# Unread bf16 products on TensorE in the waits of an attention preparation and in its first four slots

### What is the reference?

```python
# retention block, 2 layers, 8 heads of 16, on X (32, 256, 128)
for i in range(LAYERS):
    Y = _msr(_layernorm(X, ln1_w[i], ln1_b[i]), Wq[i], Wk[i], Wv[i], ...) + X
    h = _layernorm(Y, ln2_w[i], ln2_b[i])
    X = gelu(h @ ffn_w1[i] + ffn_b1[i]) @ ffn_w2[i] + ffn_b2[i] + Y
x = _layernorm(x + X)
...
# attention with 32 heads of 4, then one of 8 experts, no exchange between tokens of two sequences
q, k, v = xn @ wq, xn @ wk, xn @ wv
p = softmax(einsum('bqhd,bkhd->bhqk', q, k) / sqrt(4))
o = einsum('bhqk,bkhd->bqhd', p, v).reshape(B, S, D) @ wo + x
y = gelu(o @ w1[e] + b1[e]) @ w2[e] + b2[e]
x = _layernorm(x + y)
```

### What was edited?

A bf16 copy of 384 columns of the feed-forward weights is made once by GpSimd, after the third pack of weights has arrived. TensorE multiplies 128 of these columns with the other 256 into the bank that later takes the attention's output, and nobody reads the results. It does so 10, 14 and 14 times in front of three waits of the first unit's preparation, 24 times in front of the wait for the stacked rows of slot 0, and 4 times after each of the four steps of slots 0 to 3 (64 in all).

```diff
+IDLE = {"q": 10, "k": 14, "v": 14, "first": 24, "step": 4}
...
+        warm = sb("warm", [P, P + L], BF16)
...
# prepare(u, k), TensorE
                 if k == 2:
                     pe.wait_ge(xh_done, u + 1)
                     turn(b, lambda c: xh_a[:, c], x_turn)
+                for at, name in ((3, "q"), (5, "k"), (7, "v")):
+                    if u == 0 and k == at:
+                        idle(IDLE[name], PV_BANK)
...
# a_ready(a, j), TensorE
                 if (s, t, j) == (0, 0, 0):
+                    if u == 0:
+                        idle(IDLE["first"], PV_BANK)
                     pe.wait_ge(a_stacked[0], (u + 1) * (16 * TERMS))
                     pe.wait_ge(a_stacked[1], (u + 1) * (16 * TERMS))
...
+            def idle(n, out):
+
+                pe.wait_ge(warm_set, 1)
+                for _ in range(n):
+                    nc.tensor.matmul(out[:, 0:L], warm[:, 0:P], warm[:, P:], start=True, stop=True)
...
# slot(i), TensorE
                         if i < SLOTS:
                             a_half(i, f, half)
+                    if T < 0:
+                        idle(IDLE["step"], PV_BANK)
...
# GpSimd
                     if tuple(at) == (1, 0, ROOT_1):
                         set_ones(0)
+                        pool.wait_ge(loaded[2], 16)
+                        nc.gpsimd.tensor_copy(warm[:], w["w1"][:, 0, 0:P + L]).then_inc(warm_set, 1)
```

More of the change, by code:

```diff
@@ L291, in build @@
         x_in = [sem(f"x_in_{u}") for u in range(2)]
-        padded, ones_set = sems("padded ones_set")
+        padded, ones_set, warm_set = sems("padded ones_set warm_set")
         x1_ready = sem("x1_ready")
```

### Where does the old version spend its time?

How to read it: one execution, slowest core, us unless ns; L and a number is a source line. 1 busy time by engine, 2 the same in 40 slices (tenths; PEclk the granted TensorE clock), 3 DMA queues, 4 the chain that set the end, 5 groups by cost and what they waited for, 6 DMA issues and landing times.

```text
span 314.0 us, 5322 instructions; the slowest of 8 cores (304.6 to 314.0 us)
## 1 busy us (share of the span) xinstructions
PE 243.2 (77%) x2056; PEld 142.4 (45%) x2056; DVE 191.2 (61%) x415; ACT 140.2 (45%) x262; POOL 65.9 (21%) x125
## 2 busy tenths in 40 slices
PE   0769996589699994897349888788787888788691
PEld 0335775457355783565122332433333343335581
DVE  2595855542477746556429854578898897810334
ACT  1031124043032043243400656588878878887320
POOL 4640000331100003113394112202112111211022
PEclk9988999599899997699855565789999999997978
DMA  6910000000000000000340012301100100200101
GB/s 161 316 60 0 3 2 0 0 2 0 0 1 2 0 3 0 0 2 0 87 114 0 4 50 55 97 2 15 21 2 11 28 0 5 34 0 11 26 17 50
DMA packets 6096, 9.26 MB, mean 29 GB/s; under 512 B 744, under 2 KB 5288, under 8 KB 5944
## 3 DMA queue, kind: packets, MB, share of 16 engines
q1 hardware_dynamic: 5976, 8.87, 10.8%
q0 software_dynamic: 96, 0.07, 0.2%
HBM read 4.21 MB, written 0.52 MB: 15 GB/s over the span
## 4 chain that ended last, share of the span: by engine, by line
PE 51%; DVE 23%; ACT 8%; issue 5%; DMA 4%; SPq 3%; POOL 3%; POOLq 0%; DVEq 0%; ACTq 0%
PE bank L639 10%; PE bank L623 8%; PE bank L485 6%; DVE mx L1056 6%; PE bank L450 5%; PE bank L438 5%; ACT prob_a L795 4%; PE bank L472 4%; PE bank L549 3%; DVE xh L183 2%; DVE xh_a L183 2%; POOL rstd L177 2%; DMA pack<-first 2%; ACT pv_s L805 2%; DVE bn L163 2%
## 5 line engine op out<-in xcount | busy, mean ns | idle before, releaser
L1056 DVE TENSOR_REDUCE mx<-bank 128x2 f32<-128x512 f32 x128 | 80.9, 685 | 28.8 <-PE bank L605 27.9
L795 ACT ACTIVATE prob_a<-bank 128x512 f32<-128x512 f32 x128 | 71.2, 609 | 20.9 <-PE bank L623 20.9
L605 PE MATMUL bank<-k_rows,q_rows 32*128 32x256 bf16 x256 | 45.4, 310 | 4.9 <-DMA k_rows<-part_a 3.7
L623 PE MATMUL bank<-q_less,k_rows 32*128 32x256 bf16 x256 | 37.4, 292 | 14.3 <-ACT prob_a L795 7.1
L639 PE MATMUL bank<-prob_a,v_ones 128*8 128x256 f32 x512 | 38.2, 422 | 1.0 <-ACT prob_a L795 0.9
L623 PEld LDWEIGHTS bank<-q_less,k_rows 32*128 32x128 bf16 x256 | 11.7, 94 | 42.5 <-ACT prob_a L795 27.2
L1001 DVE TENSOR_TENSOR scratch<-bank,pack 128x512 f32<-128x512 f32 x32 | 20.2, 684 | 13.1 <-PE bank L438 12.8
L175 POOL TENSOR_TENSOR var<-mv,eps 128x4 f32<-128x4 f32 x10 | 2.0, 199 | 118.7 <-DVE mv L168 118.7
L605 PEld LDWEIGHTS bank<-k_rows,q_rows 32*128 32x128 bf16 x256 | 15.7, 98 | 11.7 <-DVE mx L1056 6.8
L639 PEld LDWEIGHTS bank<-prob_a,v_ones 128*8 128x8 f32 x512 | 11.5, 94 | 18.0 <-issue 9.3
L895 POOL CAST m_part<-mx 128x16 bf16<-128x16 f32 x16 | 4.1, 256 | 72.1 <-DVE mx L1056 72.1
(11 more groups left out here) (127 smaller groups left out, 402.7 us busy)
## 6 DMA issues: line engine op xcount, KB each, us to landing
q_rows<-part_a SPq DMA_DIRECT2D x12, 128.0 KB, 2.4
k_rows<-part_a SPq DMA_DIRECT2D x12, 128.0 KB, 2.4
pack<-third SPq DMA_DIRECT2D x1, 1286.0 KB, 13.4
pack<-second SPq DMA_DIRECT2D x1, 901.0 KB, 10.5
pack<-fourth SPq DMA_DIRECT2D x1, 835.0 KB, 14.9
pack<-first SPq DMA_DIRECT2D x1, 580.0 KB, 6.0
x<-x SPq DMA_DIRECT2D x2, 256.0 KB, 5.3
att_d<-pv_s SPq DMA_DIRECT2D x16, 32.0 KB
```

The source lines that it names most:

```text
L605: m = nc.tensor.matmul(A_BANK[(a * QUADS + j) % 3][:, i * L:(i + 1) * L], q_rows[u][rows_of(j), t, q0:q0 + P], k_rows[u][rows_of(j), t, s ...
L623: m = nc.tensor.matmul(B_BANK[place["exp", T, f] % RING][:, i * L:(i + 1) * L], k_rows[u][rows_of(j), t, k0:k0 + P], q_less[T // MT % 2][r ...
L795: nc.scalar.activation(prob_a[T % 2][:, b_head(f)].rearrange("p k q -> p (k q)"), B_BANK[place["exp", T, f] % RING][:], ACT.Exp, scale=AE ...
L1056: nc.vector.tensor_reduce(mx[a // TILES][:, :, a % TILES, j], A_BANK[(a * QUADS + j) % 3][:].rearrange("p (q k) -> p q k", q=2), AX.X, ALU.max
```

### How long did it take before?

| | |
|---|---|
| time, median of 2 runs | 317.99 us (311.68 and 324.3) |
| profiled execution | 316.21 us, its span 314.0 us on the slowest core, core 2 |
| spans of the eight cores | 304.6 to 314.0 us |
| mean granted TensorE clock of the cores | 0.876 to 0.902 |
| busy share on core 2 | PE 77%, PEld 45%, DVE 61%, ACT 45%, POOL 21% |

### What did the forecast say?

With the passes overlapping, PE at 1.2 GHz was taken to bound the slowest core. Of 10.6 us recoverable by a full clock, 7 were booked, less 1 for the steps: 6 off 316.2 us, about 310, between 304 and 317.

### Did it help?

Slower: a run takes 4.1% more time than it did.

The kernel with the change takes 329.25 us in the median against 317.37 us for the kernel before; the ratio is 1.041 (95% interval 1.034 to 1.048). It is slower.

The account below looks back on a forecast made before the run.

Parts of the forecast that it names:

- the change can gain only through the granted clock: Whole kernel: the added work sits where TensorE idles, so any gain must come from the granted clock.
- the preparation loses the clock: First unit's preparation, slowest core: PE busy 1.12 us of 3, clock falls from 1.00 to 0.85, then stays at 0.5.
- About 1 us of the last wait stays empty: Wait ahead of slot 0, 3.75 us before the change: its fillers leave about 1 us of TensorE idle.
- The price of a step: Slots 0 to 3: four fillers and two products take 0.65 us at full clock against VectorE's 0.61, costing 1 us over 16 steps.
- The 0.11 us taken for a filler: All filler rows: one filler product was estimated at 0.11 us at the full clock, 0.21 at the low one.
- The strongest way to the other side: Last wait and slots 0 to 3: clock still falls, 16 times 0.7 us lost, about 325 us; chance of slower 0.10.
- The gain of 7 us out of 10.6: 172 to 207 us, slowest core: full clock could give back at most 10.6 us, of which 7 us was booked.
- the fillers of the waits would be hidden: Waits of 2.37 and 3.75 us: fourteen fillers take 1.5 us, twenty-four 2.6 us, hidden at the full clock.

### Why was the prediction wrong?

The forecast was 310 us, 6 us faster; the kernel takes 329.25 us, 4.1% slower than before (1.034 to 1.048). The main cause is the 64 fillers in slots 0 to 3. Each of the 16 steps there is two score products, whose maxima VectorE takes. VectorE set 0.61 us a step and TensorE's two products took less; with four fillers behind them TensorE needs 0.87 us a step at the full clock and 1.48 to 1.50 us at the low one, and becomes the bound. With the step fillers alone these slots took 24.8 us on every core instead of 10.5, both at the low clock, and the kernel was 1.040 times the time of before (1.030 to 1.050). Without any filler, with only the copy of the weights left, it was 0.990 (0.982 to 0.998).

Step by step:

- That the change can gain only through the granted clock was right, and so was the reading that the preparation loses the clock. With the fillers the clock of the preparation was up again on all cores at 155 us.
- "About 1 us of the last wait stays empty", the wait for the stacked keys ahead of slot 0, was too small, and is the step that failed first. The 24 fillers cover 2.78 us of it, and 2.5 to 4.3 us stayed empty. The prediction took the wait of the kernel before for that of the kernel after. But from the value product to slot 0 it grew from 3.5 to 5.9 us in the mean: the value product ended 0.8 us after the first issue of the keys instead of 2.2 us, with the clock now full, and slot 0 started 6.7 us after that issue instead of 5.7 us. The clock fell in this wait on six of eight cores, which had 3.1 to 4.3 us empty, and held on the two with at most 2.6 us. With 46 fillers in that wait, which left 0.04 to 1.25 us empty, it stayed full on all eight cores. The Trainium skill, "TensorE: Matmul & The Clock Gate", section "Why this matters for your kernels", warns of idle gaps of TensorE between bursts of products as what drops the clock; these cores agree with it.
- The price of a step was mis-sized at the full clock. The sum had four fillers and two products at 0.65 us, and 1 us for all 16 steps. They measured 0.86 us, and 3.7 us for slots 0 to 3 (14.2 against 10.5 us, on all eight cores when the clock was held). The 0.11 us taken for a filler was right: with two fillers a step took 0.64 us. What was too small is the rest of the step, the two 32-row products with the turn to the fillers and back: the sum had 0.21 us for it, and the two steps measured leave 0.42 us (an estimate).
- The strongest way to the other side was named, the fall of the clock in the last wait with 16 times 0.7 us lost in the slots, at 325 us and with one chance in ten for any slower outcome. It is what happened on six of eight cores. Its price was 14.3 us, not 11, since a low step takes 1.5 us and not 1.3. (11 us on the 316.2 us that the forecast started from is 327, not 325.) It isn't the whole of the loss: with the clock held in that wait and through the slots on all eight cores, the kernel still took 1.028 times the time of before (1.017 to 1.038).
- Unsaid in the prediction was that the clock would hardly come back while the fillers run. With the step fillers alone PE was busy for 20.00 of 20 us, and the granted clock stayed at 0.50 on every core; where the same steps began at the full clock, on all eight cores with 46 fillers in the last wait, it stayed at 1.00. With two fillers a step instead of four, three cores came in at the full clock and lost it after 2.2 to 2.6 us of busy PE. The same page and section of the Trainium skill have TensorE kept busy without a break to get the full clock. The 20 us of busy PE at 0.50 contradict that as a rule for any product that the trace shows as busy, and the measurement decides. In the change itself three of the six low cores got the full clock back, in the last microsecond of slot 3. What kept the clock low was not settled.
- The gain of 7 us out of 10.6 wasn't there even with the clock held. With all eight cores at the full clock through slots 0 to 3, the stretch from slot 4 to the value product of the second preparation took 24.4 us in the mean against 26.0 us before, 1.7 us less, and against 24.7 us with the copy of the weights alone, 0.4 us less. The larger difference is in part chance: in the trace of before two of eight cores took 29.8 us, one of them the slowest core, from which the prediction read its 10.6 us. The clock fell again inside that stretch, though it was full when the stretch began: it was low for 3.4 to 20.0 us, and on one core the stretch still took 28.8 us.
- That the fillers of the waits would be hidden held at TensorE but not for the kernel. Without step fillers the kernel was still 1.025 times the time of before (1.010 to 1.041), and slot 0 started 15.5 us after the transpose of the first preparation, against 14.0 us before and 14.3 us with the copy alone. All cores of the five kernels with these fillers issue the keys in 4.13 to 5.70 us instead of 3.70 to 3.77 us, and an instruction page is fetched in just that stretch. The Trainium skill, "Runtime: NRT & Kernel Launch", section "Instruction fetch mechanics", has such fetches come in blocks of 16 KiB and calls their cost mostly hidden; here the 0.02 MB of the row agree with the block, and the stretched issue speaks against hidden. Whether the page causes it was not tried. The longer issue explains 1.1 us of the 3.6 us by which the span of a core, in the mean of eight, is longer without step fillers than with the copy alone; 0.9 us lie ahead of any filler, 1.3 us in the stretch behind slot 4, and their causes stay open.

### What carries over to other kernels?

Take the length of a wait from the kernel with the fillers in it, not from the one before: here it grew from 3.5 to 5.9 us. No filler was shown to be free: even without those of the steps the kernel took 1.016 (46 in the last wait) to 1.025 (24) times the time of before. In a slot that another engine bounds, compare TensorE's products and fillers with that engine's step before adding any: here 0.86 us or 1.5 us against 0.61 us, times 16. And ask whether the stage behind the warmed stretch needs the clock at all: slots 0 to 3 without fillers took 10.3 us with the full clock at their start and 10.5 us without it, and lost the clock again for the stage that would have used it.

### What did the runs show of the hardware?

- The granted clock kept its level through the steps of two 32-row products and four 128-row fillers: at 1.00 for the whole 14 us on the ten cores that came in at 1.00 (two with 24 fillers in the last wait, eight with 46), at 0.50 for over 23 us on the fourteen that came in at 0.50, with PE shown as busy nearly throughout in both. With two fillers a step the three cores that came in at 1.00 fell to 0.50 after 2.2 to 2.6 us.
- A filler of 128x256 in bf16 takes 0.11 us in a row of 46 at the full clock (5.18 us for 46). In rows of two and of four between products of 32 rows one more costs the same 0.11 us (steps of 0.64 and 0.86 us), and 0.215 us at the low clock (1.07 and 1.50 us). The two products and the turn to the fillers and back have the rest, 0.42 and 0.64 us (an estimate from these four steps).
- In the five kernels with fillers ahead of the waits the issue of six transfers on SyncE took 4.13 to 5.70 us on all 40 cores, with one instruction page landing in that stretch; in the three without them, 3.70 to 3.77 us on all 24, with none. That the page is the cause was not tried alone.
